# Two Mamba layers of a decoder: a divided front, state copies on ScalarE, a shorter last chunk, and another tail of the expert layer

**Profile.** How to read it: one execution, slowest core, us unless ns; L and a number is a source line. 1 busy time by engine, 2 the same in 40 slices (tenths; PEclk the granted TensorE clock), 3 DMA queues, 4 the chain that set the end, 5 groups by cost and what they waited for, 6 DMA issues and landing times. The chain is left out here.

```text
span 2694.0 us, 28358 instructions
## 1 busy us (share of the span) xinstructions
PE 2361.3 (88%) x8874; PEld 1077.4 (40%) x8874; DVE 1870.9 (69%) x2587; ACT 1339.3 (50%) x2213; POOL 1543.2 (57%) x1356
## 2 busy tenths in 40 slices
PE   7989899898988778888999769999889989688878
PEld 3323333333333223343433349998433333223322
DVE  2999999999999983347777241111379999994334
ACT  4556565655656443444666423332266556453333
POOL 2999999999999971150000112222179999992010
PEclk9999999999999999999999979999789999999989
DMA  4030412303031100043121059996332130300000
GB/s 179 25 125 1 143 52 84 133 10 125 1 125 52 74 0 24 19 123 63 38 39 25 6 188 329 327 329 233 105 126 79 48 125 1 125 1 22 1 9 32
DMA packets 70204, 239.03 MB, mean 89 GB/s; under 512 B 15819, under 2 KB 35799, under 8 KB 47399
## 3 DMA queue, kind: packets, MB, share of 16 engines
q1 hardware_dynamic: 58292, 183.90, 20.3%
q10 hardware_dynamic: 8018, 43.09, 4.6%
q0 software_dynamic: 3744, 10.23, 1.0%
HBM read 220.60 MB, written 16.38 MB: 88 GB/s over the span
## 5 line engine op out<-in xcount | busy, mean ns | idle before, releaser
L896 POOL TENSOR_TENSOR s_dbu<-s_dx,s_bc 128x512 f32<-128x512 f32 x768 | 968.6, 1290 | 26.4 <-DVE s_psum L564 24.8
L480 PE MATMUL s_psum<-s_hc,ident 128*128 128x512 f32 x1536 | 831.1, 634 | 151.9 <-DVE s_hc L584 131.2
L759 ACT ACTIVATE s_psum<-s_dt,s_a_neg 128x512 f32<-128x512 f32 x768 | 521.7, 688 | 576.9 <-DVE s_hc L584 576.0
L480 PEld LDWEIGHTS s_psum<-s_hc,ident 128*128 128x128 f32 x1536 | 263.8, 193 | 657.7 <-DVE s_hc L584 413.8
L584 DVE TENSOR_TENSOR s_hc<-s_psum,s_bc 128x512 f32<-128x512 f32 x624 | 419.8, 673 | 0.4 <-issue 0.4
L564 DVE TENSOR_TENSOR_SCAN s_psum<-s_psum,s_state,s_dbu 128x512 f32<-128x512 f32 x312 | 394.6, 1277 | 11.4 <-POOL s_dbu L896 6.7
L564 DVE TENSOR_TENSOR_SCAN s_psum<-s_psum,s_dbu 128x512 f32<-128x512 f32 x312 | 381.4, 1223 | 14.9 <-POOL s_dbu L896 12.5
L2015 ACT ACTIVATE s_probs<-s_banks 128x512 f32<-128x512 f32 (+3 forms) x384 | 169.6, 495 | 117.1 <-PE s_banks L1724 85.8
L2452 ACT ACTIVATE s_hidden<-s_banks,s_w 128x128 f32<-128x128 f32 x312 | 97.6, 364 | 194.3 <-PE s_banks L2244 192.5
L163 POOL TENSOR_TENSOR s_pair<-s_res 128x512 f32<-128x512 f32 x4 | 5.1, 1280 | 328.5 <-issue 327.1
L907 POOL TENSOR_TENSOR s_hc<-s_hs,s_bc 128x512 f32<-128x512 f32 x144 | 183.6, 1275 | 14.6 <-DVE s_hs L564 14.6
(11 more groups left out here) (325 smaller groups left out, 3272.6 us busy)
## 6 DMA issues: line engine op xcount, KB each, us to landing
s_bc<-fwd_rows SPq DMA_DIRECT2D x64, 1024.0 KB, 4.7
s_w<-in_moe_w SPq DMA_DIRECT2D x39, 1028.0 KB, 5.9
s_w<-in_moe_w ACTq DMA_DIRECT2D x39, 1024.0 KB, 6.8
s_bc<-m_rows SPq DMA_DIRECT2D x32, 1024.0 KB, 4.7
qk_parts<-s_parts SPq DMA_DIRECT2D x48, 128.0 KB, 1.9
s_stack_q<-qk_parts SPq DMA_DIRECT2D x96, 64.0 KB, 2.4
s_stack_k<-qk_parts SPq DMA_DIRECT2D x48, 128.0 KB, 4.4
x<-in_xT SPq DMA_DIRECT2D x4, 512.0 KB, 6.7
```

The lines of the kernel that those rows point to most:

```text
L480: pe.matmul(psum[:, SCANS + block_no % 2, :], consts["ident"][:], hc[:, unit % PRODUCTS, :], start=(n == 0), stop=(n == NS - 1)).then_inc( ...
L759: act.activation(psum[:, unit % SCANS, :], dt[:, g % 2, i // NS, :], ACT.Exp, scale=a_neg[CHUNKS[g][0]][:, i:i + 1]).then_inc(decay_ready, 1)
L896: pool.tensor_tensor(dbu[:, unit % TERMS, :], dx[:, g % 2, i // NS, :], bc[:, 2 * n, :], ALU.mult)\
```

**Timings so far.**

| what | value |
|---|---|
| time, median of 3 runs | 2694.64 us (2692.36 to 2695.38) |
| profiled execution | 2695.85 us, span 2694.0 us |
| busy share of the span, TensorE / VectorE / ScalarE / GpSimd | 88% / 69% / 50% / 57% |
| busy in 400 to 600 us (inside the scans), VectorE / GpSimd / ScalarE | 193.12 / 194.52 / 117.23 us of 200 |
| one VectorE addition of 128x512 in the front (L618) | 0.69 us |
| start of the mixer of layer 1, by its table load (L762) | 1916.30 us |
| its copy of the small product out of PSUM (L712) | 1955.27 us |
| last gate of layer 1's mixer on GpSimd (L876) | 2437.55 us |

**Task.**

```python
def mamba(h, ...):                                   # h: normed tokens
    xc, z = jnp.split(jnp.einsum('bld,ed->ble', h, inproj), 2, axis=-1)
    xc = silu(causal_conv(xc, convw, convb))         # 4 taps per channel, 512 channels
    xdbl = jnp.einsum('ble,fe->blf', xc, xproj)
    dt = softplus(jnp.einsum('blr,er->ble', xdbl[..., :R], dtw) + dtb)
    Bm, Cm = xdbl[..., R:R + 16], xdbl[..., R + 16:]
    y = ssm_scan(dt, Bm, Cm, xc, -exp(Alog)) + xc * Dp   # h = exp(dt*A)*h + dt*xc*B; y = sum_n h*C
    return jnp.einsum('ble,de->bld', y * silu(z), outproj)
...
for e in range(8):                                   # expert layer, top 2 of 8
    gate_e = jnp.sum(jnp.where(top_i == e, top_w, 0.0), axis=-1)
    out = out + gate_e[:, None] * (gelu(xf @ w1[e] + b1[e]) @ w2[e] + b2[e])
```

**Patch.** In the first chunk the input product runs on the centred tokens, and the RMS factor is multiplied on VectorE as the product leaves PSUM. Of the four channel blocks one is still convolved by TensorE and three by VectorE (four scaled additions each, on a `state` buffer that holds the taps). Softplus of the first chunk is made for two blocks before the loop and for the other two inside it. The norm's sums over two halves are paired on GpSimd first, and loads are reordered. The copies of scan ends that VectorE made move to ScalarE, ahead of the decay that overwrites the bank. The last chunk feeds the output product block by block, squares it out of PSUM, and gates, scales and adds on VectorE. In the expert layer the bias goes into `x` before the experts, ScalarE scales the first result, and the tail has one addition and a transpose per tile.

```diff
@@ mixers, ScalarE: the decay @@
                 elif unit >= SCANS:
-                    act.wait_ge(product_ready, own(unit - SCANS + 1))
+                    last = unit - SCANS
+                    act.wait_ge(product_ready, own(last + 1))
+                    if CHUNKS[last // UNITS][2] + 1 < BCH:
+                        act.activation(state[:, last % UNITS:last % UNITS + 1], psum[:, unit % SCANS, CH - 1:CH], ACT.Copy)\
+                           .then_inc(kept, 1)
+                        act.wait_ge(kept, (last // UNITS + 1) // 2 * own(UNITS) + own(last % UNITS + 1))
                 act.activation(psum[:, unit % SCANS, :], dt[:, g % 2, i // NS, :], ACT.Exp,
                                scale=a_neg[CHUNKS[g][0]][:, i:i + 1]).then_inc(decay_ready, 1)
@@ mixers, VectorE @@
-            def keep(g, i):
...
+            def keep_first_x(m):
+                dve.wait_ge(first_x, m + 1)
+                dve.wait_ge(rms_rstd_ready, 1)
+                dve.tensor_tensor(pad[:, m, TAPS - 1:TAPS - 1 + CH], first_bank(m), rms_rstd[0], ALU.mult)\
+                   .then_inc(first_kept, 1)
+
+            def fold(m, j):
+                tap, total_u = state[:, j * EB + m:j * EB + m + 1], u[:, 0, m, :]
+                if j == 0:
...
+                    dve.tensor_scalar(total_u, pad[:, m, 0:CH], tap, None, ALU.mult).then_inc(folded, 1)
+                else:
+                    dve.wait_ge(folded, folds.index((m, j - 1)) + 1)
+                    dve.scalar_tensor_tensor(out=total_u, in0=pad[:, m, j:j + CH], scalar=tap, in1=total_u,
+                                             op0=ALU.mult, op1=ALU.add).then_inc(folded, 1)
...
+            for k in range(KD):
+                scale_first_in(k)
             center(0)
             center(1)
-            scale_xn(0)
+            for m in range(KD + 1):
+                keep_first_x(m)
+            fold(1, 0)
+            fold(2, 0)
+            keep_first_x(3)
+            for j in range(1, TAPS):
+                fold(1, j)
+                fold(2, j)
+            for j in range(TAPS):
+                fold(3, j)
+            for c in range(2):
+                scale_xn(c)
+                scale_first_res(c)
             center(2)
-            scale_xn(1)
+            first_relu(0)
+            first_relu(1)
             center(3)
-            dve.wait_ge(soft_ready, 1)
-            for e in range(EB):
+            for e in range(KD):
...
-                    if CHUNKS[g][2] + 1 < BCH and i % 2:
-                        keep(g, i)
@@ mixers, end of the last chunk, TensorE / VectorE / ScalarE @@
+                    if g == NC - 1 and i in (58, 59):
+                        last_res(i - 58)
+                    if g == NC - 1 and i in (62, 63):
+                        for m in range(KD):
+                            last_out(m, i - 62)
-            for m in range(KD):
-                for k in range(EB):
-                    out(NC - 1, m, k)
+            for k in (2, 3):
+                for m in range(KD):
+                    last_out(m, k)
...
+            last_gate()
             if post is not None:
                 for m in range(KD):
-                    scale_y(NC - 1, m)
+                    last_scale(m)
+            for m in range(KD):
+                last_add(m)
...
+                    act.activation(tail[:, m, :], bank(w), ACT.Square).then_inc(last_squared, 1)
@@ mixers, ScalarE and GpSimd, first chunk inside the loop @@
+                    if g == 0 and i in (4, 5):
+                        first_abs(i - 2)
+                        first_relu(i - 2)
+                    if g == 0 and i == 6:
+                        first_soft(1)
...
+                    if g == 0 and i in (18, 22):
+                        add_relu(0, 2 + (i - 18) // 4)
+                    if g == 0 and i in (20, 24):
+                        times_u(0, 2 + (i - 20) // 4)
@@ expert layer @@
+            add_bias(0)
+            add_bias(1)
             dve.wait_ge(held_ready, 1)
...
+            def join(c):
+                for t in range(4 * c, 4 * c + 4):
+                    dve.wait_ge(half_ready, t + 1)
+                    dve.scalar_tensor_tensor(out=rows_in[:, 1, t, :], in0=rows_in[:, 1, t, :], scalar=share[:, 1, t:t + 1],
+                                             in1=rows_in[:, 0, t, :], op0=ALU.mult, op1=ALU.add).then_inc(y_ready, 1)
+
+            def add_turned(c):
+                dve.wait_ge(y_turned, c + 1)
+                xv = x[:, :, c * CH:(c + 1) * CH]
+                dve.tensor_tensor(xv, xv, banks[:, 2 * c:2 * c + 2, :], ALU.add)
```

More of the change, by code:

```diff
@@ L304, in place @@
                 tile[kind, g, m] = len(tile)
-        for kind, count in (("x", EB), ("conv", EB), ("rows", 1), ("dt", EB)):
-            place(kind, 0, count)
+        place("conv", 0, 1)
+        place("rows", 0, 1)
+        for m in range(KD):
+            tile["dt", 0, m] = len(tile)
         place("x", 1, EB)
+        for m in range(KD, EB):
+            tile["dt", 0, m] = len(tile)
+        folds = [(m, j) for j in range(TAPS) for m in (1, 2)] + [(3, j) for j in range(TAPS)]
         for g in range(NC + 1):
@@ L316, in mixers @@
                 place("dt", g + 1, EB)
-            if g and post is not None:
+            if g and g < NC and post is not None:
                 place("var", g - 1, 1)
@@ L330, in stat, with first_bank, relu_of @@
         def stat(c, var):
-            return psum[:, SCANS + c % 2 if var else c, :]
+            if var:
+                return psum[:, SCANS if c == 1 else SCANS + 1, :]
+            return psum[:, c % 2, :]
+        def first_bank(m):
+            return psum[:, SCANS + 2 + m if m < KD else m, :]
+        def relu_of(g, e):
+            return pad[:, e, 0:CH] if g else dt[:, 1, e, :]
         def tokens(t, k, g):
@@ L357, in spread, with load_x @@
                   .then_inc(row_loaded[n // 2], 16)
-            if source is not None:
-                for c in range(NCH):
+            def load_x(c):
+                if source is not None:
                     sp.dma_start(x[:, :, at(c)], dram[source][:, :, at(c)]).then_inc(source_loaded[c], 16)
+            load_x(0)
             sp.dma_start(w_in[:, :, 0:EI], dram[f"{first}_in"][:, :, 0:EI]).then_inc(in_x_loaded, 16)
-            sp.dma_start(taps[:], dram[f"{first}_taps"]).then_inc(taps_loaded, 16)
+            load_x(1)
             for r, run in enumerate(runs):
@@ L398, in mean @@
             def mean(c):
[L399 to L402, removed]
+                if c:
+                    pe.wait_ge(ln_paired, c)
+                    if c >= 2:
+                        pe.wait_ge(ln_centered, c - 1)
+                    mm = pe.matmul(stat(c, 0), consts["ones"][:], hc[:, c % 2, :], start=True, stop=True)
+                else:
+                    if source is not None:
+                        pe.wait_ge(source_loaded[0], 16)
+                    for k in range(KD):
+                        mm = pe.matmul(stat(0, 0), consts["ones"][:], x[:, k, at(0)], start=(k == 0), stop=(k == KD - 1))
@@ L403, in mean, with late_variance @@
                 mm.then_inc(ln_mean, 1)
             def variance(c):
-                pe.wait_ge(ln_squared, c + 1)
-                if c >= 2:
-                    pe.wait_ge(ln_log, c - 1)
+                pe.wait_ge(squares_paired, c + 1)
+                pe.matmul(stat(c, 1), consts["ones"][:], squares[c % 2][:, 0, :], start=True, stop=True).then_inc(ln_var, 1)
+            def late_variance(c, k):
+                if k == 0:
+                    pe.wait_ge(ln_squared, c + 1)
+                    pe.wait_ge(ln_log, 1 if c == 2 else c)
+                mm = pe.matmul(stat(c, 1), consts["ones"][:], squares[c % 2][:, k, :], start=(k == 0), stop=(k == KD - 1))
+                if k == KD - 1:
+                    mm.then_inc(ln_var, 1)
@@ L409, in variance, with first_in_x @@
+            def first_in_x(m):
+                if m == 0:
+                    pe.wait_ge(x_scaled, KD)
+                    pe.wait_ge(ln_centered, 1)
                 for k in range(KD):
-                    mm = pe.matmul(stat(c, 1), consts["ones"][:], squares[c % 2][:, k, :],
+                    mm = pe.matmul(first_bank(m), w_in[:, k, m * P:(m + 1) * P], res[:, k, at(0)],
                                    start=(k == 0), stop=(k == KD - 1))
-                mm.then_inc(ln_var, 1)
+                mm.then_inc(first_x, 1)
@@ new lines, in first_conv, with first_rows @@
+            def first_conv(m):
+                w = tile["conv", 0, m]
+                pe.wait_ge(taps_first_loaded, 16)
+                pe.wait_ge(front, 1)
+                pe.wait_ge(first_kept, m + 1)
+                for j in range(TAPS):
+                    mm = pe.matmul(bank(w), taps[:, m * TAPS + j, :], pad[:, m, j:j + CH], start=(j == 0), stop=(j == TAPS - 1))
+                mm.then_inc(work_ready[w % 2], 1)
+            def first_rows(k, n):
+                w = tile["rows", 0, 0]
+                if n == 0:
```

(193 more changed lines are left out.)

123 lines of the change are left out of this document (65 added, 58 removed).

**Effect.** Change in run time: -2.8%.

The changed kernel takes 2620.98 us, median of 4 runs (2614.98 to 2626.03), against 2695.01 us for the kernel before: a ratio of 0.9722, 95% interval 0.971 to 0.9734. The profiled execution's span is 2617.8 us.

A forecast was written before the change was run, and what follows sets the result against it. Fronts and tails were taken as serial chains, the loop as bound by VectorE and GpSimd, both about 97% busy. Fronts 34, mixer tails 18, expert tail 10 and state copies 8 sum to 70 us saved: 2624 us, range 2600 to 2652.

The forecast's parts named there:

- Fronts and tails lie bare on the path, so what leaves them comes off the end: Fronts and tails overlap with no scans, so each is a serial chain and savings there shorten the whole kernel.
- 34 us net from the fronts, 22 us earlier each and 5 us back: Each layer's front: small product some 15 us earlier, softplus and pairs 7 us, 5 us returned; about 17 us net.
- The 5 us returned as late softplus and four GpSimd operations: Inside the loop, four more GpSimd operations and ScalarE's late softplus give back some 5 us of a front's gain.
- Ends of the last chunks, 10 and 8 us: Mixer tails, last gate to end of additions: about 10 us saved in layer 0, about 8 in layer 1.
- three quarters of the output product would be done early: Mixer tails: this, squares from PSUM and faster VectorE operations take about 10 us off layer 0's 19.7 us.
- Expert tail, 12 us less 1 to 2: Expert layer's end: 26.4 us becomes about 14, saving 12 us, less 1 to 2 for bias additions in the routing.
- State copies, 8 us net, capped by GpSimd: VectorE loses about 20 us of copies in layer 0, half in layer 1; GpSimd's work caps it: 8 us net.
- The way to a slower kernel, copies that delay every decay: ScalarE's copy and wait delay decays in six chunks by 0.5 us, 312 times: about 2790 us; slower had 0.03.

**Why the prediction was right, and which terms were off.**

The main cause of the gain is the pair of divided fronts. With the fronts alone put back and everything else kept, the kernel took 2652.36 us against 2620.98 us: by the ratios to the kernel before (0.9839 and 0.9722) the fronts are worth 31.5 us of the 75 us that the change saves. With only the convolution put back on TensorE (all four channel blocks) it took 2635.21 us, 14.6 us more, and with only the deferred half of softplus moved ahead of the loop 2632.53 us, 13.5 us more; if the two add, an estimate from these runs, about 3 us are left for the early input product and the rest of the front. The first scan of each mixer starts 22.20 and 22.14 us earlier (66.15 to 43.95 us, and 57.53 to 35.39 us from the start of layer 1's mixer), and the first chunk behind it then takes 5.4 and 7.2 us longer than with the old front (155.59 against 150.19 us, and 156.87 against 149.69).

Point by point:

- **Fronts and tails lie bare on the path, so what leaves them comes off the end.** This held. The stages between, with the same attention and coupling code, moved by 1.6 us together. The loops themselves (-2.65 and +1.69 us) hide two effects that nearly cancel: the moved state copies shorten them by 11.0 us, and the work left to the first chunks lengthens them by 12.6 us.
- **34 us net from the fronts, 22 us earlier each and 5 us back.** The whole was near (31.5 us). Its parts were shifted: the small product (for B, C and dt, behind the convolution) came 12.9 and 13.1 us earlier, not 15, and the part behind it lost 9.3 and 9.0 us, not 7. The convolution on VectorE is a part of it: with all four blocks on TensorE again, the first scan came 7.5 and 8.4 us later. In layer 0 TensorE's clock took some of the lead: at a granted clock of 0.50 its small product left PSUM 3.5 us after the last SiLU, against 1.3 us in layer 1 at 1.00.
- **The 5 us returned as late softplus and four GpSimd operations.** This is the step that failed, in its cause. With all of softplus made ahead of the loop, the first chunks became only 1.9 and 3.1 us shorter, of the 5.4 and 7.2 us that return; GpSimd was rid of 8 us of work in each, but then waited 9.7 us for VectorE instead of 2.4 and 3.6. So 3.5 and 4.1 us return for another reason than softplus. The trace of the changed kernel shows a candidate, other work that the new front leaves to the first chunk, though no run took it away by itself. In this timeline ScalarE sits at the norm of a later chunk, behind TensorE's late sum of squares (L446), and the next decay and scan come late:

```profile
71.37 1.02 PE L446 MATMUL s_psum<-s_dx,ones 128*128 128x512 f32 x2
...
72.43 0.69 ACT L808 ACTIVATE s_gate<-s_psum,eps 128x512 f32<-128x512 f32 x1 [2.98 <-PE s_psum L446]
...
74.92 0.15 ACT L935 ACTIVATE s_state<-s_psum 128x1 f32<-128x1 f32 x1
75.11 0.69 ACT L938 ACTIVATE s_psum<-s_dt,s_a_neg 128x512 f32<-128x512 f32 x1
...
75.83 1.23 DVE L652 TENSOR_TENSOR_SCAN s_psum<-s_psum,s_dbu 128x512 f32<-128x512 f32 x1 [0.75 <-ACT s_psum L938]
```

  The norm of the chunk before that, twelve microseconds earlier, cost the scans a wait of 1.61 us. How much of the 3.5 and 4.1 us such waits are stays open.
- **Ends of the last chunks, 10 and 8 us.** Measured 9.64 and 8.46 us. The step that three quarters of the output product would be done early did not come about: of its 16 records 4 ran ahead of the last sum, 4 more by the end of the gate (978.65 us), and 8 stayed behind it. The rest of the chain is shorter: the gate takes 0.69 us on VectorE instead of 1.26 on GpSimd, and the two last additions 1.28 us instead of 2.94. How the gain divides between the two was not tested.
- **Expert tail, 12 us less 1 to 2.** Measured 11.25 us over the expert layer: 12.1 us from the loading of the results onward (32.36 to 20.24 us), less 0.9 us by which the part ahead of it, where the bias additions now stand, became longer (327.83 to 328.70 us). The forecast had put sixteen joins and four additions at about 14 us; at 0.48 and 1.22 us each they add up to 12.6 us, and with the waits between them VectorE's part measured 13.7 us, so the slip did no harm.
- **State copies, 8 us net, capped by GpSimd.** With the copies back on VectorE the kernel took 2630.13 us, 9.4 us more by the ratios. VectorE was freed of 30.4 us of copies and 6.6 us of waits before them, and the units shortened by 11.0 us; in layer 0, VectorE's waiting rose by 15.8 us between 100 and 970 us (19.8 to 35.6), 6.4 of it for GpSimd's terms and 6.6 for ScalarE's decays. Over the whole program its waits ahead of scans rose from 37.8 to 64.8 us. So the cap is real, and ScalarE's new work is as much of it as GpSimd.
- **The way to a slower kernel, copies that delay every decay.** It did not come about. Decays have slack in most places, since ScalarE stood waiting for VectorE 194 us ahead of its copies and 287 us ahead of its decays, over the whole program.

The four measured terms, 31.5, 18.1, 11.25 and 9.4 us, make 70 us of the 74 us between the medians; the rest is within the spread of the runs (2614.98 to 2626.03 us). The first and the last were measured by putting that part back; the other two are differences of stages between the two kernels, and no run undid them alone. That the forecast sum, 34 + 18 + 10 + 8 = 70 us, met it so closely is in part luck: the fronts gave 2.5 us less than forecast, and the expert tail and the copies 2.7 us more.

**What to carry to other kernels.**

In a pipelined kernel look first at the part ahead of the first loop iteration: here the engines ran one after another in it, and splitting one engine's serial work over two, and starting the loop on half of its inputs, shortened the program by 31.5 us for 44.3 us of earlier first scans, some 70%. Price what is deferred into the first iterations separately, since it lands among busy engines (GpSimd for 152 of the 156 us of the first chunk); it gave back 5 to 7 us of 22. An in-order engine counts with all that stands behind the shortened step: giving the convolution to VectorE also let TensorE do the next product in the gaps.

**What the runs showed of the hardware that was not expected.**

In these traces VectorE and GpSimd block one another on operands in SBUF, by whole instructions. In the changed kernel GpSimd's term started at 71.01 us and took 1.27 us; VectorE's scaling of 128x1024, issued at 71.22, lasted 2.14 us instead of the 1.22 us that it takes in the front; and GpSimd's addition issued at 72.23 lasted 2.25 us instead of 1.27:

```profile
71.01 1.27 POOL L1084 TENSOR_TENSOR s_dbu<-s_dx,s_bc 128x512 f32<-128x512 f32 x1
71.22 2.14 DVE L680 TENSOR_TENSOR s_xn<-s_res,s_gate 128x1024 f32<-128x1024 f32 x1
...
72.23 2.25 POOL L1048 TENSOR_TENSOR s_dt<-s_dt 128x512 f32<-128x512 f32 x1
```

Each ends about 1.1 us after the other has ended (72.28, 73.36 and 74.48 us). Scans and weighings, with one operand in PSUM, keep their 1.22 and 0.67 us beside GpSimd's terms. The Trainium skill, "SBUF — State Buffer", section "Who interferes with whom", says that a VectorE instruction with two SBUF inputs contends with a GpSimd instruction that reads SBUF, that the port pair they share is an exclusive lock, and that the order of issue decides which of the two blocks. The trace agrees, with the three ends above. So VectorE lost its advantage for operations on SBUF operands once the terms had begun: in the run that made all of softplus ahead of the loop, an addition and two products between 43.92 and 48.92 us took 1.65 to 1.76 us on it instead of 0.68.
